# Softmax attention, scores handed over bank by bank, and ScalarE copying part of the turned probabilities

**Trace summary.** How to read it: one execution, slowest core, us unless ns; L and a number is a source line. 1 busy time by engine, 2 the same in 40 slices (tenths; PEclk the granted TensorE clock), 3 DMA queues, 4 the chain that set the end, 5 groups by cost and what they waited for, 6 DMA issues and landing times. The chain is left out here.

```text
span 1660.9 us, 35665 instructions
## 1 busy us (share of the span) xinstructions
PE 1475.7 (89%) x13960; PEld 1095.8 (66%) x13960; DVE 1164.3 (70%) x2721; ACT 867.3 (52%) x2522; POOL 302.6 (18%) x180
## 2 busy tenths in 40 slices
PE   7789878979944799999999999999999999976993
PEld 6654453467931477777787687677677777766783
DVE  3549755957236788888798898887788888844641
ACT  2136525622512476676677567567467667643232
POOL 1026434722610101101100110110110110110053
PEclk9899999999967899999999999999999999988897
DMA  7000000014741112202202212211211220110455
GB/s 288 1 1 1 1 1 1 1 30 127 168 93 41 20 52 65 59 21 65 71 14 62 68 18 61 65 31 48 65 23 56 65 58 21 53 27 1 134 154 126
DMA packets 164116, 93.69 MB, mean 56 GB/s; under 512 B 110676, under 2 KB 156117, under 8 KB 161645
## 3 DMA queue, kind: packets, MB, share of 16 engines
q1 hardware_dynamic: 157805, 83.02, 18.0%
q0 software_dynamic: 6144, 8.39, 3.0%
HBM read 72.89 MB, written 18.48 MB: 55 GB/s over the span
## 5 line engine op out<-in xcount | busy, mean ns | idle before, releaser
L1990 DVE SCALAR_TENSOR_TENSOR gd_fm<-banks,gd_taps,gd_fm 128x1020 f32<-128x1020 f32 (+2 forms) x192 | 244.0, 1272 | 14.1 <-ACT gd_fm L1794 9.6
L1524 PE MATMUL banks<-normed_t,weights 128*128 128x512 f32 x512 | 241.1, 610 | 14.2 <-PEq L107 8.1
L1976 POOL TENSOR_TENSOR gd_att_t<-gd_gram_q,gd_decay 128x1024 f32<-128x1024 f32 x32 | 75.0, 2366 | 888.5 <-DVE gd_sol L2109 888.5
L1524 PEld LDWEIGHTS banks<-normed_t,weights 128*128 128x128 f32 x512 | 95.3, 194 | 108.7 <-issue 97.0
L345 PE MATMUL banks<-weights,normed_t 128*128 128x256 f32 (+2 forms) x704 | 153.4, 377 | 5.9 <-PEq L107 5.9
L345 PEld LDWEIGHTS banks<-weights,normed_t 128*128 128x128 f32 x704 | 132.6, 205 | 21.9 <-issue 7.0
L883 ACT ACTIVATE soft_probs<-banks,soft_shift 128x128 f32<-128x128 f32 (+1 forms) x256 | 103.8, 425 | 63.6 <-DVE soft_shift L813 63.1
L1794 ACT ACTIVATE gd_fm<-banks,gd_taps 128x1024 f32<-128x1024 f32 x64 | 71.2, 1113 | 113.3 <-PE banks L1524 113.0
L1595 PE MATMUL banks<-gd_w_out_head,gd_spare 128*128 128x256 f32 x512 | 115.3, 384 | 2.6 <-ACT gd_spare L1899 2.6
L1595 PEld LDWEIGHTS banks<-gd_w_out_head,gd_spare 128*128 128x128 f32 x512 | 98.6, 193 | 22.9 <-issue 9.9
L1799 ACT ACTIVATE gd_fm<-gd_fm 128x1024 f32<-128x1024 f32 x64 | 66.4, 1073 | 86.0 <-DVE gd_fm L1990 86.0
(11 more groups left out here) (290 smaller groups left out, 3327.3 us busy)
## 6 DMA issues: line engine op xcount, KB each, us to landing
gd_decay<-decay_rows SPq DMA_DIRECT2D x16, 1024.0 KB, 5.0
moe_w_gu<-in_expert_gu SPq DMA_DIRECT2D x32, 352.0 KB
weights<-in_qkvz SPq DMA_DIRECT2D x16, 512.0 KB, 3.7
moe_w_down<-in_expert_down SPq DMA_DIRECT2D x32, 176.0 KB
token_sums<-consts SPq DMA_DIRECT2D x4, 1152.0 KB
moe_summed<-token_sums SPq DMA_DIRECT2D x16, 256.0 KB, 4.5
weights<-in_qkvz SPq DMA_DIRECT2D x16, 256.0 KB, 5.6
gd_w_out_head<-in_w_out SPq DMA_DIRECT2D x16, 256.0 KB, 5.2
```

The costliest lines, as they stand in the source:

```text
L1524: ins = pe.matmul(ps[:, 4 + 2 * (b % 2) + n, :], w_qkv[:, kk, b * P:(b + 1) * P], c.normed_t[:, kk, n * 512:(n + 1) * 512], start=(kk == 0 ...
L1976: pool.tensor_tensor(att[:, v, :, :], gram_q[:, :, :], decay[:, v, :, :], ALU.mult).then_inc(att_ready, 1)
L1990: ins = dve.scalar_tensor_tensor(out=to[:, :, back:], in0=by_seq(4 + 2 * (b % 2))[:, :, 0:SEQ_LEN - back], scalar=taps[:, h, b, TAPS - 1 - ...
```

**Timings so far.**

| what | value |
|---|---|
| median of 3 runs | 1653.72 us (1651.51 to 1662.29) |
| profiled execution | 1662.89 us, span 1660.9 us |
| PE busy | 1475.7 us (89%) |
| DVE busy | 1164.3 us (70%) |
| ACT busy | 867.3 us (52%) |
| POOL busy | 302.6 us (18%) |
| first softmax loop, 130 to 214 us | PE 72.40, DVE 67.43, ACT 45.39, POOL 48.85 us busy of 84 |
| second softmax loop, 260 to 330 us | PE 62.50, DVE 60.22, ACT 45.28, POOL 47.05 us busy of 70 |

**Computes.**

```python
# b: keys and values shared by all heads, strictly causal, first row has nothing to see
scores = jnp.einsum('bhtd,bsd->bhts', q, k) * scale
scores = jnp.where(mask[None, None, :, :], scores, NEG_BIG)
attn = jax.nn.softmax(scores, axis=-1)
attn = attn * row_valid[None, None, :, None].astype(attn.dtype)
out = jnp.einsum('bhts,bsd->bhtd', attn, v)
...
# c: keys and values per head from a latent, window of 128 and 16 persistent keys
mask = (ki <= qi) & ((qi - ki < WINDOW) | (ki < PERSIST))
scores = jnp.einsum('bqhd,bkhd->bhqk', q, k) * scale
scores = jnp.where(mask[None, None], scores, jnp.finfo(scores.dtype).min)
attn = jax.nn.softmax(scores, axis=-1)
out = jnp.einsum('bhqk,bkhd->bqhd', attn, v).reshape(B, S, D)
```

**Change tried.** The semaphores between scores, maxima and exponentials now count banks instead of units: each bank's maximum waits only for that bank's scores, its exponentials only for its shift, and the next mask in that bank only for those exponentials. TensorE's loop issues mask and scores of bank 0, then the transposes of unit u-3, then mask and scores of bank 1. The row maximum and the shift are two instructions of half the width per unit. Of the three copies of turned probabilities in a group VectorE keeps the first, and ScalarE does the other two ahead of its exponentials. The first hunk, which only renames the semaphores, is left out.

```diff
...
@@ -673,7 +673,7 @@
                     s, half = divmod(g, KEY_HALVES)
                     pool.wait_ge(act_copied, jobs.index((1, half, s // 2)) + 1)
                     if g >= 2:
-                        pool.wait_ge(scores_ready, (6 // KEY_HALVES) * (g - 1))
+                        pool.wait_ge(scores_ready, 2 * (6 // KEY_HALVES) * (g - 1))
                     pool.tensor_tensor(k_blocks[:, g % 2, :, :],
                                        k_t[:, half, s * 256:(s + 1) * 256].unsqueeze(1).to_broadcast([P, 4, SEQ_LEN]),
                                        spread(c.const("head4"), [P, 4, SEQ_LEN]), ALU.mult).then_inc(k_spread, 1)
@@ -728,31 +728,30 @@
                     if t % 2:
                         ins.then_inc(proj_ready, 1)
 
-                def scores(u):
+                def scores(u, bank):
                     s, half, tt, heads = units[u]
-                    if u == 0:
+                    if u == 0 and bank == 0:
                         pe.wait_ge(act_copied, len(jobs))
                         pe.wait_ge(masks_ready, 3)
-                    if u % 3 == 0:
+                    if u % 3 == 0 and bank == 0:
                         pe.wait_ge(k_spread, KEY_HALVES * s + (half if latent else 0) + 1)
                     if u >= 2:
-                        pe.wait_ge(probs_ready, u - 1)
+                        pe.wait_ge(probs_ready, 2 * (u - 2) + bank + 1)
                     nh = len(heads) // 2
                     width = (tt + 1) * P
-                    for bank in range(2):
-                        pe.matmul(ps[:, 2 * (u % 2) + bank, :], eye16[:, :],
-                                  mask16[tt][:, :].unsqueeze(1).to_broadcast([P, nh, width]), start=True, stop=False)
+                    at = ps[:, 2 * (u % 2) + bank, :]
+                    pe.matmul(at, eye16[:, :], mask16[tt][:, :].unsqueeze(1).to_broadcast([P, nh, width]), start=True, stop=False)
                     par = (KEY_HALVES * s + (half if latent else 0)) % 2
-                    for bank in range(2):
-                        rows = slice(64 * bank, 64 * bank + 64)
-                        ins = pe.matmul(ps[:, 2 * (u % 2) + bank, :], q_t[rows, half, (2 * s + tt) * P:(2 * s + tt + 1) * P],
-                                        k_blocks[rows, par, heads[0]:4:2 if tt else 1, 0:width], start=False, stop=True)
-                    ins.then_inc(scores_ready, 1)
+                    rows = slice(64 * bank, 64 * bank + 64)
+                    pe.matmul(at, q_t[rows, half, (2 * s + tt) * P:(2 * s + tt + 1) * P],
+                              k_blocks[rows, par, heads[0]:4:2 if tt else 1, 0:width], start=False, stop=True
+                              ).then_inc(scores_ready, 1)
 
                 def turn(u):
                     pe.wait_ge(normalised, u + 1)
                     if u:
-                        pe.wait_ge(turned_copied, u)
+                        pe.wait_ge(first_copied, (u + 2) // 3)
+                        pe.wait_ge(second_copied, u - (u + 2) // 3)
                     else:
                         pe.wait_ge(v_copied, SEQS)
                     for i in range(8):
@@ -762,7 +761,8 @@
 
                 def values(g):
                     s, half = divmod(g, 2)
-                    pe.wait_ge(turned_copied, 3 * g + 3)
+                    pe.wait_ge(first_copied, g + 1)
+                    pe.wait_ge(second_copied, 2 * g + 2)
                     if g == 0:
                         pe.wait_ge(pads_cleared, 1)
                     if g >= 2:
@@ -777,9 +777,11 @@
 
                 for u in range(len(units) + 5):
                     if u < len(units):
-                        scores(u)
+                        scores(u, 0)
                     if 3 <= u <= len(units) + 2:
                         turn(u - 3)
+                    if u < len(units):
+                        scores(u, 1)
                     if u >= 4 and (u - 4) % 3 == 2:
                         values((u - 4) // 3)
 
@@ -801,23 +803,24 @@
                             ins = dve.tensor_tensor(to, part, row.unsqueeze(1).to_broadcast([P, 2, HEADS // 2, HD]), ALU.add)
                     ins.then_inc(v_copied, 1)
 
-                def row_max(u):
+                def row_max(u, bank):
                     s, half, tt, heads = units[u]
-                    nh = len(heads)
-                    dve.wait_ge(scores_ready, u + 1)
-                    if u >= DEPTH:
-                        dve.wait_ge(probs_ready, u - DEPTH + 1)
-                    dve.reduce_max(top[:, u % DEPTH, 0:nh], ps[:, 2 * (u % 2):2 * (u % 2) + 2, :].rearrange(
-                        "p b (h n) -> p (b h) n", n=(tt + 1) * P), AX).then_inc(top_ready, 1)
-                    dve.wait_ge(top_ready, u + 1)
-                    dve.tensor_scalar(shift[:, u % DEPTH, 0:nh], top[:, u % DEPTH, 0:nh], -0.25, None,
+                    nh = len(heads) // 2
+                    mine = slice(bank * nh, (bank + 1) * nh)
+                    dve.wait_ge(scores_ready, 2 * u + bank + 1)
+                    if u >= DEPTH and bank == 0:
+                        dve.wait_ge(probs_ready, 2 * (u - DEPTH + 1))
+                    dve.reduce_max(top[:, u % DEPTH, mine], ps[:, 2 * (u % 2) + bank, :].rearrange(
+                        "p (h n) -> p h n", n=(tt + 1) * P), AX).then_inc(top_ready, 1)
+                    dve.wait_ge(top_ready, 2 * u + bank + 1)
+                    dve.tensor_scalar(shift[:, u % DEPTH, mine], top[:, u % DEPTH, mine], -0.25, None,
                                       ALU.mult).then_inc(shift_ready, 1)
 
                 def invert_totals(u):
                     s, half, tt, heads = units[u]
                     nh = len(heads)
                     r = recip[:, u % DEPTH, 0:nh]
-                    dve.wait_ge(probs_ready, u + 1)
+                    dve.wait_ge(probs_ready, 2 * u + 2)
                     if u >= DEPTH:
                         dve.wait_ge(normalised, u - DEPTH + 1)
                     if latent:
@@ -827,17 +830,12 @@
                         dve.wait_ge(inverted, u + 1)
                         dve.tensor_scalar(r, r, c.const("row_valid")[:, tt:tt + 1], None, ALU.mult).then_inc(recip_ready, 1)
 
-                def copy_turned(u):
-                    s, half, tt, heads = units[u]
-                    g = u // 3
-                    dve.wait_ge(probs_turned, u + 1)
+                def copy_turned(g):
+                    dve.wait_ge(probs_turned, 3 * g + 1)
                     if g >= 2:
                         dve.wait_ge(values_ready, g - 1)
-                    to = probs_t[:, g % 2, heads[0]::2, 1:3, :] if tt else probs_t[:, g % 2, :, 0, :]
-                    from_banks = ps[:, 4:6, :].rearrange("p b (h n) -> p (b h) n", n=P)
-                    if tt:
-                        from_banks = from_banks.rearrange("p (h k) n -> p h k n", k=2)
-                    dve.tensor_copy(to, from_banks).then_inc(turned_copied, 1)
+                    dve.tensor_copy(probs_t[:, g % 2, :, 0, :], ps[:, 4:6, :].rearrange("p b (h n) -> p (b h) n", n=P)
+                                    ).then_inc(first_copied, 1)
 
                 def copy_values(g):
                     s, half = divmod(g, 2)
@@ -847,11 +845,12 @@
 
                 for u in range(len(units) + 5):
                     if u < len(units):
-                        row_max(u)
+                        row_max(u, 0)
+                        row_max(u, 1)
                     if 1 <= u <= len(units):
                         invert_totals(u - 1)
-                    if 3 <= u <= len(units) + 2:
-                        copy_turned(u - 3)
+                    if 3 <= u <= len(units) + 2 and u % 3 == 0:
+                        copy_turned((u - 3) // 3)
                     if u >= 4 and (u - 4) % 3 == 2:
                         copy_values((u - 4) // 3)
 
@@ -872,18 +871,36 @@
                                              bias=c.weight("b_bk" if dst else "b_bq", False)[:, half:half + 1])
                     ins.then_inc(act_copied, 1)
 
-                for u, (s, half, tt, heads) in enumerate(units):
-                    act.wait_ge(shift_ready, u + 1)
+                def copy_turned(u):
+                    g, heads = u // 3, units[u][3]
+                    act.wait_ge(probs_turned, u + 1)
+                    if g >= 2:
+                        act.wait_ge(values_ready, g - 1)
+                    act.activation(probs_t[:, g % 2, heads[0]::2, 1:3, :], ps[:, 4:6, :].rearrange(
+                        "p b (h k n) -> p (b h) k n", n=P, k=2), ACT.Copy).then_inc(second_copied, 1)
+
+                def exponentials(u):
+                    s, half, tt, heads = units[u]
                     if u >= DEPTH:
                         act.wait_ge(probs_turned, u - DEPTH + 1)
                         act.wait_ge(recip_ready, u - DEPTH + 1)
                     w = (tt + 1) * P
-                    flat = ps[:, 2 * (u % 2):2 * (u % 2) + 2, :].rearrange("p b n -> p (b n)")
```

(25 more changed lines are left out.)

**Predicted.** No engine has much room in the softmax unit loops; TensorE has about 0.4 us of slack per unit. Parted score matmuls add 34 us, about a quarter absorbed: +26 us, 1680 us, range 1660 to 1698.

**After the run.** The edit cost 2.1% of the run time.

The changed kernel took 1693.61 us as the median of 4 runs (1690.89 to 1695.83), beside 1654.82 us for the kernel before: 38.8 us more. The ratio on record is 1.021 with a 95% interval of 1.0168 to 1.0253 (the quotient of the two medians is 1.023): slower, clear of the noise, by about 2%.

The account below looks back on a forecast made before the run.

Parts of the forecast that it names:

- The direction and the mechanism: Softmax unit loops: parting the two banks' side-by-side score matmuls ends their overlap; slower by over 1% given 0.68.
- likeliest case: Whole kernel: about a quarter of TensorE's added work is absorbed, giving +26 us and 1680 us.
- sum of +26 us: Both softmax loops: 34 us of added TensorE work over 48 units, about a quarter of it absorbed.
- The term for TensorE's added work: Score matmuls on TensorE: 1.8 us instead of 1.13, 0.7 us more per unit, 34 us over 48 units.
- The new wait for VectorE's copy: TensorE waits 1.3 us in each of 16 groups for VectorE's remaining copy, behind a bank's maximum and the reciprocals.
- The slack: TensorE in the softmax unit loops: about 0.4 us free per 3.25 us unit, the most that could absorb added work.
- largest term: TensorE's added score work from parting the banks: 0.7 us per unit, 34 us over 48 units.
- The relief: VectorE loses two of three 1.22 us copies to ScalarE, for about 0.3 us more per unit in halved maxima.

**Why the prediction was right, and which of its steps were not.**

**The cause.** In the kernel before, the score matmuls of a unit's two banks, one on rows 0-63 of the array and one on rows 64-127, ran side by side in 1.13 us. The change puts a mask and eight transposes between them, and then each bank takes 1.12 us alone. TensorE's busy time in the two softmax loops rose from 134.8 to 185.1 us, while it had only 17.3 us of idle time there, of which 14.5 were used up: 50.3 - 14.5 = 35.8 us longer loops (48.2 and 32.3 us where the same records are compared), beside 38.8 us between the medians. Three kernels show it. With the pair of score matmuls put back and everything else of the change kept, the kernel took 1655.82 us, beside 1660.52 us for the kernel before. With nothing changed in the kernel before but a mask put between the two score matmuls, it took 1719.35 us, and each bank alone 1.12 us; the two loops grew by 63.1 us, of which an estimated 29 us were a lowered TensorE clock and 34 us the order itself. With both score matmuls of the kernel before left side by side but on the same rows (which leaves out half of the scores), four records took 1.98 us instead of 1.13.

The Trainium skill, "TensorE: Matmul & The Clock Gate", section "Part 3: Packing small matmuls — row/col tiling", says that matmuls on distinct tiles of the array can run concurrently. The trace of the kernel before agrees for two halves of 64 rows: two records start at 151.69 us and four are done 1.13 us later.

**The direction and the mechanism held.** The prediction read the overlap from pairs of records with one start time, said that the change would end it, and forecast 1680 us; 1693.61 came, inside its range of 1660 to 1698 but 13.6 us above its likeliest case. Its sum of +26 us stands against 38.8 us between the medians.

**The term for TensorE's added work was too small.** It was put at 0.7 us per unit, 34 us over 48 units; measured were 48.2 us with equal records (50.3 us between the row maxima), 1.0 us per unit. There were two reasons. A bank's two records were priced at 0.9 us from a long run of 128x512 matmuls at 0.47 us a record; in a kernel with both banks on the same rows, without masks in between, four records took 1.91 us from their start to that of the transposes, against 1.06 in the changed kernel with its pair put back, so the overlap alone was worth 0.85 us. And a unit that alternates mask and scores took 0.30 us more again, 3.67 against 3.37 us, a term that the prediction didn't have. From start to start the two add up to 1.15 us, somewhat more than the busy time shows.

The Trainium skill, "TensorEngine Tiling (Array Packing)", section "Key Properties", says that a change of tiling mode drains TensorE. These runs fit with it: masks and transposes use 128 rows and scores 64, so alternating by bank means four switches per unit instead of two, and the unit takes 0.30 us more. That a drain is the cause is not shown; no run separates it from other costs of the alternation.

**The new wait for VectorE's copy didn't come.** The prediction expected 1.3 us of TensorE waiting in each of 16 groups for the one copy that stayed on VectorE, and so let only a quarter of the added work be absorbed. TensorE's idle time in both loops together was 2.8 us. It overlooked that TensorE multiplies the values of the group before in just that step. The timeline of the kernel after:

```profile
164.84 1.12 PE L746 MATMUL banks<-soft_k_blocks,soft_q_t 64*128 64x512 f32 x2
...
165.89 1.51 PE L773 MATMUL banks<-soft_probs_t,soft_v_pad 128*32 128x256 f32 x32
...
167.33 0.39 PE L743 MATMUL banks<-soft_mask,soft_eye 128*128 128x512 bf16 x1
...
167.66 1.12 PE L746 MATMUL banks<-soft_k_blocks,soft_q_t 64*128 64x512 f32 x2
167.68 1.22 DVE L837 COPY soft_probs_t<-banks 128x1024 f32<-128x1024 f32 x1
...
169.00 1.06 PE L758 MATMUL banks<-consts,soft_probs 128*128 128x128 f32 x8 [0.22 <-issue]
```

While the copy is late (it ends at 168.90), TensorE has the values, 1.51 us, to do, and the next transposes start 0.22 us late. The slack itself was read well: up to 0.4 us per unit, 19 us, and 17.3 us measured. It doesn't follow from the durations that the prediction lists (1.06, 0.59, 1.13 and a third of 1.5 us fill more than the 3.25 us of a unit, as records overlap at their ends); it does follow from TensorE's idle time before the transposes in the same stretch, 7.7 us in 20 units. The two errors had opposite signs: too little work, 34 us for 48.2, and too little absorbed, 8 us for 14.5. So the sum came nearer than its largest term, and that part was luck.

**The relief was rightly given little.** With ScalarE doing two of three copies and nothing else changed in the kernel before, it took 1660.29 us beside 1660.52. VectorE had 28.5 us less to do in loops that got no shorter. TensorE's waits for copies fell from 13.1 to 5.3 us, but 1.5 us more of waits for exponentials and 3.9 us without a visible cause came in their place, so its idle time in the loops fell by only 2 us (17.3 to 15.3); and the same work kept it busy for 3.7 us longer, at a granted clock of 0.95 and 0.96 instead of 0.98. Whether the copies lowered the clock is not shown.

**What to carry to other kernels.**

Two matmuls that use different halves of the array's rows and stand next to each other are one unit of work (1.13 us for both here, 1.12 us for one alone): look for pairs of records with the same start before splitting a hand-over between them, and if a bank must be handed over alone, signal it alone but issue the pair together, as the run with the pair put back did at no cost. Count a matmul's price in its own surroundings, not from a long run of a similar one. Where an engine is busy for 89% of a loop, a change that takes work off its neighbours can win at most the other 11%, and here won none of it.

**What the runs showed of the hardware that was not expected.**

**The clock can stay low through full work.** In the kernel that alternated masks and scores by bank and changed nothing else, TensorE idled for 1.71 us before 118.86 us, while the first loop filled. The granted clock then fell to 0.50 (1.2 GHz of 2.4), and it stayed there from 130 to 150 us while TensorE was busy 10.00 of each 10.00 us. The second loop did the same. That cost an estimated 32 us over both loops. The kernel before idled longer in the same place, 2.87 us before 121.44 us, and its clock fell too (the next four score records took 2.08 us), but the four that started at 125.17 us took 1.13 us again: its loops have a mean of 0.98. The changed kernel had no such gap in the fill, only one of 1.13 us before 131.16 us, and both its loops ran at 1.00. The hand-over by bank is not enough for that: with the pair of score matmuls put back TensorE idled for 0.92 and 1.01 us in the fill, and the clock fell to 0.50 from 118 to 121 us. What makes the clock come back early in one kernel and late in another stays open.

**A tiny VectorE instruction can wait for GpSimd.** The shift of a bank is two or four numbers per row and mostly takes 0.17 us. Timeline of the kernel after:

```profile
163.66 1.89 POOL L685 TENSOR_TENSOR soft_probs<-soft_probs,soft_recip 128x1024 f32<-128x1024 f32 x1 [1.74 <-DVE soft_recip L831]
...
164.44 1.14 DVE L816 TENSOR_SCALAR soft_shift<-soft_top 128x4 f32<-128x4 f32 x1
...
165.69 0.37 ACT L893 ACTIVATE soft_probs<-banks,soft_shift 128x128 f32<-128x128 f32 x1 [1.41 <-DVE soft_shift L816]
```

It took 1.14 us here and ended at 165.58, when GpSimd's 1.89 us instruction ended (165.55), and ScalarE had waited 1.41 us for it. In the first loop the shifts took 24.1 us (47 of them) after the change and 7.0 us (23) before. TensorE was the bound, so it cost nothing here. The Trainium skill, "SBUF — State Buffer", section "🎯 Summary: rules for kernel authors", says that VectorE in its two-port mode and GpSimd block each other fully, the second to issue waiting. These rows agree in that the later of the two ended with the earlier; that this shift ran in the two-port mode no row shows.
